# Router weights of pairs 1 to 3 in a mixture of experts: spread over partitions by DMA through DRAM in place of a selector matmul

**Profiler page.** How to read it: one execution, slowest core, us unless ns; L and a number is a source line. 1 busy time by engine, 2 the same in 40 slices (tenths; PEclk the granted TensorE clock), 3 DMA queues, 4 the chain that set the end, 5 groups by cost and what they waited for, 6 DMA issues and landing times.

```text
span 384.1 us, 7095 instructions
## 1 busy us (share of the span) xinstructions
PE 305.5 (80%) x2879; PEld 173.2 (45%) x2879; DVE 218.4 (57%) x692; ACT 150.0 (39%) x224; POOL 45.3 (12%) x51
## 2 busy tenths in 40 slices
PE   0727749897995879999999683989999999647991
PEld 0317636465774724333333360345555555413560
DVE  0074397672589274676669759123553637764456
ACT  1012100013331224123323311698888987458420
POOL 8234053200013000000002100000010101100012
PEclk9966758999997557999999966699999999888898
DMA  8997000000000000000000003000000000000001
GB/s 240 330 241 193 0 0 2 0 2 3 3 3 0 2 1 0 2 0 1 2 0 2 0 0 41 23 2 2 2 1 2 2 2 3 2 0 0 2 5 37
DMA packets 10257, 11.02 MB, mean 29 GB/s; under 512 B 8098, under 2 KB 8357, under 8 KB 9971
## 3 DMA queue, kind: packets, MB, share of 16 engines
q1 hardware_dynamic: 9072, 8.06, 8.7%
q10 hardware_dynamic: 819, 2.38, 1.8%
q0 software_dynamic: 336, 0.16, 0.3%
HBM read 10.06 MB, written 0.69 MB: 28 GB/s over the span
## 4 chain that ended last, share of the span: by engine, by line
PE 51%; DVE 23%; ACT 12%; issue 6%; POOL 5%; DMA 2%; POOLq 0%; SPq 0%; DVEq 0%; ACTq 0%
PE ps L223 48%; ACT SP_ L417 6%; DVE Z L513 3%; DVE yrec L617 2%; POOL rstd L292 2%; DVE up_sb L709 2%; ACT LQ_ L437 2%; DVE stat L497 1%; DMA qrows<-qp 1%; PE ps L1250 1%; DVE mv L503 1%; DVE up_sb L713 1%; ACT mT L411 1%; ACT up_sb L374 1%; DVE SP_ L584 1%
## 5 line engine op out<-in xcount | busy, mean ns | idle before, releaser
L417 ACT ACTIVATE SP_<-ps 128x1152 f32<-128x1152 f32 x64 | 68.8, 1131 | 19.0 <-PE ps L223 18.9
L223 PE MATMUL ps<-TA,w 64*128 64x384 f32 (+1 forms) x240 | 63.5, 627 | 8.1 <-ACT LQ_ L437 3.6
L292 POOL TENSOR_TENSOR rstd<-rstd,mhalf 96x4 f32<-96x4 f32 (+1 forms) x17 | 19.0, 1116 | 257.3 <-DVE rstd L508 257.3
L223 PE MATMUL ps<-RH,LQ_ 102*128 102x384 bf16 x192 | 40.7, 342 | 8.3 <-DMA LQ_<-qrows 6.7
L374 ACT ACTIVATE up_sb<-ps 128x384 f32<-128x384 f32 (+1 forms) x44 | 21.6, 492 | 56.9 <-PE ps L223 54.9
L223 PE MATMUL ps<-SP_,c 128*32 128x192 f32 x768 | 38.8, 336 | 1.4 <-DVE mT L776 0.6
L223 PEld LDWEIGHTS ps<-TA,w 64*128 64x128 f32 (+1 forms) x240 | 22.3, 217 | 29.0 <-issue 11.9
L223 PEld LDWEIGHTS ps<-SP_,c 128*32 128x32 f32 x768 | 22.9, 111 | 15.8 <-issue 10.9
L223 PEld LDWEIGHTS ps<-RH,LQ_ 102*128 102x128 bf16 x192 | 16.1, 101 | 28.8 <-issue 12.1
L709 DVE TENSOR_TENSOR up_sb<-up_sb,ps 128x384 f32<-128x384 f32 (+1 forms) x33 | 18.1, 550 | 13.7 <-ACT up_sb L374 13.4
L223 PE MATMUL ps<-up_sb,c 128*64 128x192 f32 (+1 forms) x176 | 24.0, 352 | 1.9 <-DVE up_sb L713 1.9
(11 more groups left out here) (233 smaller groups left out, 450.0 us busy)
## 6 DMA issues: line engine op xcount, KB each, us to landing
LQ_<-in_rep_dram SPq DMA_DIRECT2D x8, 576.0 KB, 20.1
w<-in_w_dram ACTq DMA_DIRECT2D x1, 1345.5 KB, 11.1
c<-in_c_dram SPq DMA_DIRECT2D x1, 1177.0 KB, 15.5
xP<-in_patches_dram SPq DMA_DIRECT2D x3, 256.0 KB, 4.1
xP<-in_patches_dram ACTq DMA_DIRECT2D x3, 256.0 KB, 6.9
out_dram<-Y SPq DMA_DIRECT2D x8, 48.0 KB, 1.6
qrows<-qp SPq DMA_DIRECT2D x2, 144.0 KB, 4.6
LQ_<-qrows SPq DMA_DIRECT2D x16, 18.0 KB
```

The source lines that it names most:

```text
L223: return nc.tensor.matmul(out_, lhsT, rhs, start=start, stop=stop, **k)
L292: nc.gpsimd.tensor_tensor(part, part, mhalf[:, 0:tiles], ALU.pow).then_inc(S["rstd"], 1)
L417: nc.scalar.activation(TH[:, r % 4, :, :], ps[:, 3 * (r % 2):3 * (r % 2) + 3, 0:CW], ACT.Tanh).then_inc(S["tanh"], 1)
```

**Old kernel.**

| | us |
|---|---|
| median of 3 runs | 387.64 (386.67 to 387.69) |
| the profiled execution's own time | 386.22 |
| its span | 384.1 |
| TensorE, VectorE, ScalarE, GpSimd busy | 305.5, 218.4, 150.0, 45.3 |
| pair 0: first selector matmuls start | 150.99 |
| pair 0: filler matmuls (6) | 151.42 to 152.82 |
| pair 1: first gate multiplication starts | 162.19 |
| pair 1, pair 2, pair 3, about | 162.8 to 181.4, to 200.1, to 219.0 |
| sync queue: 16 loads of 18 KB issued, from 237.49 | 4.98 |
| ScalarE: one copy or SiLU of 128x384 from PSUM | 0.49 |
| first matmul of the tanh stage; one image of it | 239.85; 10.4 |

**Computes.**

```python
probs = jax.nn.softmax(flat @ router_w.T, axis=-1)        # 8 experts
tp, ti = jax.lax.top_k(probs, 2)
tp = tp / (jnp.sum(tp, axis=-1, keepdims=True) + 1e-09)
weights = jnp.sum(tp[..., None] * jax.nn.one_hot(ti, 8), axis=1)
for e in range(8):
    hh = jax.nn.silu(flat @ w1[e].T) * (flat @ w3[e].T)   # 170 hidden units an expert
    out = out + weights[:, e:e + 1] * (hh @ w2[e].T)
```

**Modification.** Weights of pairs 1 to 3 by way of DRAM.

The 24 weight rows of pairs 1 to 3 are summed to 8 float32 rows by three small matmuls (`sel`'s 32 new columns) into bank 7, copied to SBUF by ScalarE, stored to DRAM (`wrows`) by three DMAs, and read back by 18 DMAs a pair, each of which repeats one expert's row of 1536 bytes over the partitions of one segment of a tile. They land in `WB`, which has two pairs' worth of room inside `LQ_` of images 2 to 7, so the selector of these images is loaded after the query rows instead of at the start. VectorE waits for all of a pair's loads at the pair's beginning; the third pair's loads wait until pair 1 has been gated. TensorE waits for ScalarE's copy in pair 0 and does 4 filler matmuls there, not 6. VectorE's loop over pairs is written out.

```diff
+SEGMENTS = [(m, lo - 128 * m, min(128 * m + 128, hi) - 128 * m, lo // HID)
+            for m in range(MT)
+            for lo, hi in ((max(128 * m, HID * e), HID * (e + 1)) for e in range(NE))
+            if lo < min(128 * m + 128, hi)]
+HELD = 2
...
+    wrows = nc.dram_tensor("wrows", (PAIRS - 1, NE, CW), F32, kind="Internal").ap()
...
-        sel = sb("sel", [3 * NE, MPAD], BF16)
+        sel = sb("sel", [3 * NE, MPAD + 32], BF16)
...
+        WB = LQ_[:, HELD:, :, :].rearrange("p b c q -> p (b c q)").bitcast(F32)[:, 0:2 * MT * CW].rearrange(
+            "p (s m n) -> p s m n", s=2, m=MT)
+        WR = qr[:, :, :].rearrange("p t u -> p (t u)")[:, 0:CW]
...
-            for b in range(B):
+            for b in range(HELD):
                 sp.dma_start(chunks[:, b, :], rep_d).then_inc(S["ld_rep"], 16)
+
+            sp.wait_ge(S["wr"], 1)
+            for g in range(PAIRS - 1):
+                sp.dma_start(wrows[g], WR[32 * g:32 * g + NE, :]).then_inc(S["st_w"], 16)
+            sp.wait_ge(S["st_w"], 16 * (PAIRS - 1))
+            for g in range(1, PAIRS):
+                if g > 2:
+                    sp.wait_ge(S["hh"], (g - 1) * MT)
+                for m, lo, hi, e in SEGMENTS:
+                    sp.dma_start(WB[lo:hi, g % 2, m, :], wrows[g - 1, e].unsqueeze(0).to_broadcast([hi - lo, CW])
+                                 ).then_inc(S[("ld_w1", "ld_w2", "ld_w3")[g - 1]], 16)
...
             sp.wait_ge(S["st_q"], 32)
+            sp.wait_ge(S["hh"], PAIRS * MT)
             for b in range(B):
                 for half in range(2):
...
+            for b in range(HELD, B):
+                sp.dma_start(chunks[:, b, :], rep_d).then_inc(S["ld_rep_mid" if b < 4 else "ld_rep_end"], 16)
...
+            act.wait_ge(S["wr_mm"], 1)
+            nc.scalar.copy(WR, bank(7, P, CW)).then_inc(S["wr"], 1)
...
             def gated(g):
+                dve.wait_ge(S[("ld_w1", "ld_w2", "ld_w3")[g - 1]], 16 * len(SEGMENTS))
+                dve.wait_ge(S["hh"], g * MT)
                 for m in range(MT):
...
-                    V_.tensor_tensor(hh[0:rows, m % 2, :], bw[0:rows, m % 2, :], ps[0:rows, bk + 2, 0:CW],
+                    V_.tensor_tensor(hh[0:rows, m % 2, :], bw[0:rows, m % 2, :], WB[0:rows, g % 2, m, :],
                                      ALU.mult).then_inc(S["hh"], 1)
...
-            with dve.Fori(1, PAIRS - 1) as g:
+            for g in range(1, PAIRS):
                 gated(g)
-            gated(PAIRS - 1)
...
                 if m == 2:
-                    keep_busy(6)
+                    for g in range(1, PAIRS):
+                        last = mm(ps[32 * g - 32:32 * g, 7, 0:CW], sel[:, MPAD:MPAD + 32], wT[:, g * CW:(g + 1) * CW])
+                    last.then_inc(S["wr_mm"], 1)
+                    pe.wait_ge(S["wr"], 1)
+                    keep_busy(4)
...
             def mixture(g):
                 down(g - 1, MT - 2)
                 for m in range(MT):
-                    up(g, m)
+                    up(g, m).then_inc(S["up_mm"], 1)
                     if m == 0:
                         down(g - 1, MT - 1)
                     if m >= 2:
                         down(g, m - 2)
-                    spread_weights(g, m)
...
-            pe.wait_ge(S["ld_rep"], 16 * B)
+            pe.wait_ge(S["ld_rep"], 16 * HELD)
...
+                if b == HELD:
+                    pe.wait_ge(S["ld_rep_mid"], 16 * (4 - HELD))
+                if b == 4:
+                    pe.wait_ge(S["ld_rep_end"], 16 * (B - 4))
```

More of the change, by code:

```diff
@@ L81, in early_fusion @@
         S = {n: ctx.enter_context(nc.semaphore(n)) for n in (
-            "ld_x0", "ld_x1", "ld_txt", "ld_eye", "ld_w64", "ld_c", "ld_tok", "ld_b", "ld_b2", "ld_hot", "ld_rep", "st_q", "ld_q0", "ld_q", "st_out",
+            "ld_x0", "ld_x1", "ld_txt", "ld_eye", "ld_w64", "ld_c", "ld_tok", "ld_b", "ld_b2", "ld_hot", "ld_rep", "ld_rep_mid", "ld_rep_end", "st_w", "ld_w1", "ld_w2", "ld_w3", "st_q", "ld_q0", "ld_q", "st_out",
             "filled", "gc_ready", "gt_ready", "lnw_ready",
@@ L97, in early_fusion @@
             "xr", "rT_mm", "rT", "lg_mm", "lg_max", "lg_exp", "wp3", "wT_mm", "wT", "up0_mm", "up_mm", "silu", "bw", "hh",
-            "dn_mm", "ym", "ymT_mm", "h2",
+            "wr_mm", "wr", "dn_mm", "ym", "ymT_mm", "h2",
             "z3", "aT_mm", "aT", "q_mm", "k_mm", "qp", "kb", "kp", "bld_mm", "tanh", "al_mm", "amax", "aexp", "pn",
@@ L712, in gated @@
                     after(dve, "dn_mm", g * MT + max(m - 1, 0))
-                    V_.tensor_tensor(hh[0:rows, m % 2, :], bw[0:rows, m % 2, :], ps[0:rows, bk + 2, 0:CW],
+                    V_.tensor_tensor(hh[0:rows, m % 2, :], bw[0:rows, m % 2, :], WB[0:rows, g % 2, m, :],
                                      ALU.mult).then_inc(S["hh"], 1)
-                    if m == 5 and not (isinstance(g, int) and g == 0):
+                    if m == 5:
                         add_mixture(g - 1)
-                    if isinstance(g, int) and g == PAIRS - 1:
+                    if g == PAIRS - 1:
                         for c0, m0 in ((0, 0), (1, 3), (2, 6)):
@@ L1456, in _layout @@
     owner[:HALL] = np.arange(HALL) // HID
-    d["sel"] = np.concatenate([owner[None] == np.arange(NE)[:, None]] * 3).astype(f)
+    d["sel"] = np.concatenate([np.concatenate([owner[None] == np.arange(NE)[:, None]] * 3).astype(f),
+                               np.tile(np.eye(NE, 32).astype(f), (3, 1))], 1)
     halves = (np.tile(np.eye(U), (3, IB * NCH)) * 0x3F80).astype(np.uint16)
```

**Predicted.** TensorE was taken to set the pace in pairs 1 and 2, VectorE to become the limit in pair 3. Gain -7.2, pair 0 +0.9, stall and clock +2.5 sum to -3.8 us: 383.8 us, range 380.5 to 389.0.

**Effect.** Slower: a run takes 1.8% more time than it did.

The changed kernel takes 394.03 us (median of 4 runs, 391.36 to 395.84) where the kernel before takes 387.15 us beside it (385.99 to 387.69): a ratio of 1.0176, with a 95% interval of 1.0106 to 1.0247. The profiled execution took 395.18 us, with a span of 393.1 us.

A forecast was written before the change was run, and what follows sets the result against it.

The forecast's parts named there:

- The loads of 2.09 MB would move at 245 GB/s and be there about 2 us after they were wanted: Pair 1's weights take 8.5 us, land near 163.5 to 165.5; VectorE wants them near 162.8, stalling about 2 us.
- 18 issues at 0.31 us would take 5.6 us: Before pair 1, eighteen weight loads at 4.98 / 16 = 0.31 us an issue follow the stores, until about 161.2.
- A dipping clock might cost 0.5 us: During pair 1's stall for its weights the clock dips, costing perhaps 0.5 us besides the stall of about 2 us.
- Pairs 1 and 2 would give back 3.0 us each: Without the selector matmul TensorE's tile step falls from 1.59 to 1.32 us: 11 x 0.27 = 3.0 us a pair.
- Pair 3 would give back 1.2 us: In pair 3 VectorE, busy 16.83 of 18.90 us, becomes the limit, so the gain is only about 1.2 us.
- Pair 3's loads would land near 190, before they are wanted: Pair 3's weight loads are issued near 180 and land near 190, before 195.
- TensorE's wait in pair 0 would cost 0.9 us: TensorE waits for three small matmuls and ScalarE's copy before four fillers; down products begin about 0.9 us later.
- The late selector loads would not be felt: The late selector loads, 3.5 MB in some 14 us from about 243, land before image 2 needs them at about 260.
- one way to a slower kernel: Weight loads land 20.1 us after issue, near 176, stalling pair 1 for 13 us, not 2; end near 395 us.

**Why the prediction was wrong.**

The forecast was 383.8 us, 3.8 us less than before; the changed kernel took 394.03 us, 6.9 us more than the 387.15 of the kernel before beside it.

**The main cause: the weight loads of a pair land too late, above all because their row counts split unevenly over the DMA engines.** The 18 loads of pair 1 needed 18.2 us from first issue to last landing, and VectorE stood still for 11.9 us ahead of its first gate multiplication. In their last 4 us pair 3's loads kept a mean share of only 0.13 and 0.10 of the 16 engines busy, about two engines' worth. With the same 18 loads and the same bytes cut at multiples of 16 rows, and nothing else changed, pair 1's loads landed after 12.4 us and the kernel took 385.9 us, level with the kernel before (0.9993, 0.9962 to 1.0024). With the uneven cuts kept and every partition reading its own row of DRAM, it took 394.1 us, so a hot row is not the reason. No trace here names the engine of a single load; that two engines carry the last part is read from the share and from what the even cuts changed. The even cuts also brought 351 small DMA packets more, just as many as one for each engine of a load, if a load goes by the largest divisor of its rows up to 16.

The row counts are not the whole of the lateness. With even cuts 4.8 us of extra waiting and 2.1 us of slower work behind it in pair 1 (17.32 in place of 15.26) were left, of 14.3 us of waiting and slow clock in the changed kernel. So the uneven split cost about 7.4 us, and the other 6.9 us stayed with loads of which 17 have to be issued, in 9.1 us, before the last can start.

Step by step:

- *The loads of 2.09 MB would move at 245 GB/s and be there about 2 us after they were wanted.* This step failed, and it is the one that turned the sign. The 245 GB/s had been read off the selector's loads of 96 rows, a multiple of 16. The weights' loads averaged 2.09 MB / 18.2 us = 115 GB/s. With its weights there in advance VectorE stands still for 1.4 us at this place, so the loads' part of the stall was 11.9 - 1.4 = 10.5 us, not 2. The short rows of 1536 bytes are not the reason: early in pair 3's loads such rows moved at 251 GB/s. The Trainium skill, page "DMA: Bandwidth & Descriptors", section "Why a DMA increments its semaphore by 16 and not by 1", has the rule: a copy uses the largest number of engines up to 16 that divides its slowest dimension. By it 86 rows are two engines' work; this trace agrees, with the 0.13 above.
- *18 issues at 0.31 us would take 5.6 us.* Too low: in the changed kernel the last of them started 9.7 us after the first, some taking 1.15 and 1.75 us. With even cuts it was still 9.1 us to the start of the last issue and 3.3 us from there to its landing. So even cuts alone left a stall of 6.2 - 1.4 = 4.8 us.
- *A dipping clock might cost 0.5 us.* After TensorE's long pause the granted clock was 0.53 on average for 6.7 us, and an up product took 1.65 us in place of 0.92. Pair 1 then took 17.81 us, where with its weights ready it took 15.26: 2.55 us.
- *Pairs 1 and 2 would give back 3.0 us each.* The mechanism was right, the size a little low: without the selector matmul, and with the weights there, each took 15.26 us in place of 18.66, which is 3.40 us.
- *Pair 3 would give back 1.2 us.* Wrong: it gave nothing (17.96 us after, 17.91 before). VectorE was busy 17.28 of these 17.91 us already; the 16.83 of 18.90 us that the forecast used came from a stretch that began late and ran on past pair 3's last multiplication, and so showed slack that is not there.
- *Pair 3's loads would land near 190, before they are wanted.* Wrong for the same reason as pair 1's: they were issued from 188.55, landed at 206.05 and stretched the time from pair 2's first multiplication to pair 3's from 15.26 to 16.50 us, 1.24 us.
- *TensorE's wait in pair 0 would cost 0.9 us.* It cost about 0.5: the down products began 2.30 us after the first selector matmul (150.19 to 152.49), where it was 1.83 in the kernel before (150.99 to 152.82).
- *The late selector loads would not be felt.* Right: with even cuts, pair 1's weights ready and the selector loaded late, the profiled execution was 8.2 us ahead of the kernel before at pair 3's last multiplication (209.23 against 217.42), and still 8.2 at the end of its span (375.9 against 384.1). The medians differ by 6.6 us (378.83 against 385.40).

The forecast also named one way to a slower kernel: loads that land 20.1 us after issue, for an end near 395 us. It came close in time by luck and not by its reason: it took the landing time of the selector's large loads as the model, while these were held up by their row counts and their issues.

The account closes. Up to pair 3's last multiplication the changed kernel is 224.03 - 217.42 = 6.6 us behind. The pieces are -3.4 twice, -0.6 since SiLU no longer waits for the selector matmul at pair 1's start (VectorE's idle time there is 1.4 us in place of 2.03), -0.8 by which this execution was ahead at pair 0's first selector matmul (150.19 against 150.99; no run isolates why), +0.5, +10.5, +2.55 and +1.24: together 6.6. In the chain of waits VectorE takes up the result of the tanh stage's last image at these times, before and after:

```profile
326.59 0.57 DVE ast L773
...
332.93 0.57 DVE ast L802
```

That is 6.3 us, and at the end of the span (393.1 against 384.1) it is 9.0. So in the profiled execution another 2.7 us come after the tanh stage, where the mean granted clock of the last 64.1 us was 0.79 in place of 0.86; this part differed from kernel to kernel (1.0 us with every partition reading its own row, 0.4 with even cuts) and no run here isolates it.

That nothing else in the change eats its gain is shown by the run with even cuts and pair 1's weights loaded in advance (constants in place of the router's weights): 378.83 us, a ratio of 0.9813 (0.9766 to 0.9861) to the kernel before.

**What to carry to other kernels.**

Before a transfer is priced by a measured GB/s, compare its row count with that of the loads it was measured on: here 18 loads with counts such as 86 and 82 kept only 0.10 to 0.13 of the 16 engines busy in their last 4 us, and the same bytes cut at multiples of 16 rows landed 5.7 us sooner. Count the issues as well: from the first to the start of the last, pair 1's took 9.7 us with the uneven cuts and 9.1 with the even ones. Where a replacement moves work off the limiting engine, ask first when its data are there: 6.8 us were saved in pairs 1 and 2, and 14.3 us of waiting and slow clock were bought. And the slack of a stage is to be read from its own first to last instruction, as a window that begins or ends beside the stage shows slack that the stage has not.

**What was not expected of the hardware.**

- An issue on the sync queue took 0.25 to 0.42 us for most of the loads with uneven row counts, but up to 2.63 us for some, while earlier loads had not landed yet; with all loads of a multiple of 16 rows it took 0.42 to 0.43 us as a rule and at most 1.69.
- After a pause of 10.5 us TensorE needed about 6 us of pair 1 to get back to the full clock, and after one of 4.8 us about 5; until then an up product took up to 1.65 us, not 0.92.
